# The order of the steps of sixteen interleaved transformer passes, and how each unit's mask gets in

## The diff under test

`ORDER` is another merge of the same lanes, and the bit tables choose another way in for some units. No function changes, nor the number of banks or buffers. Counted over the tables, ACT's copied units (`PRIMED`) are self max 9 to 4, self exp 27 to 25, cross max 16 to 18, cross exp 41 to 43, l2 max 8 to 7, l2 exp 10 to 8, in all 111 to 105. Units whose mask DVE adds (`ADDED`) are self 119 to 124, cross 112 to 110, l2 90 to 87, in all 321 both times. Capped units are 59 to 55. What is in no table falls to PE: in `l2` 89 to 99 units of both kinds, in `self` and `cross` 188 both times.

```diff
 ADDED = {
     "self": (
-        "10000001 11111111 11111111 11111111 11111110 11111111 11100111 11111111 "
+        "11001111 11110111 11111111 11111111 11111111 11111111 11101111 11111111 "
         "11111111 11111111 11111111 11111111 11111111 11111111 11111111 11111111"),
     "cross": (
-        "00001111 11111111 11101011 11111111 11111111 11001111 11111111 10100111 "
-        "11011111 11111111 11111111 11111111 11111111 11111111 01100111 11110111"),
+        "10001111 11111110 11101011 11111111 11111111 11001111 11111111 10100011 "
+        "11111111 11111111 11111111 11111111 10111111 01111111 01100111 11110111"),
     "l2": (
-        "11111111 00111111 00110110 11101111 00010110 10011111 01110101 11110111 "
-        "11111110 11111010 11010000 11110000 11111111 11111111 10111010 00000111"),
+        "11111111 00010111 00100110 11111111 00010110 00111111 01110101 11110111 "
+        "11111110 11111010 11010000 01110000 11111111 11111111 10111010 00000111"),
 }
 CAPPED = (
-    "00000011 00000000 01101111 00000110 11100100 11101110 11100000 11100000 "
-    "11111101 11101001 10101000 10000000 11111101 11101100 00000000 10110110")
+    "00000011 00000000 01001111 00000110 11100100 11101110 01100000 11100000 "
+    "11111101 11101001 10101000 10000000 11111101 11101100 00000000 10001010")
 PRIMED = {
     ("self", "max"): (
-        "01111110 00000000 00000000 00000000 00000001 00000000 00011000 00000000 "
+        "00110000 00001000 00000000 00000000 00000000 00000000 00010000 00000000 "
         "00000000 00000000 00000000 00000000 00000000 00000000 00000000 00000000"),
     ("self", "exp"): (
-        "00100000 00010000 00011110 00001000 00001000 00011110 00001100 00001000 "
-        "00000010 00000000 00000111 00000100 00001100 00001000 11101000 00000000"),
+        "00110000 00000000 00011110 00001000 00001000 00011110 00001100 00001000 "
+        "00000010 00000000 00000111 00000000 00001100 00001000 11001000 00000000"),
     ("cross", "max"): (
-        "11110000 00000000 00010100 00000000 00000000 00110000 00000000 01011000 "
-        "00100000 00000000 00000000 00000000 00000000 00000000 10011000 00001000"),
+        "01110000 00000001 00010100 00000000 00000000 00110000 00000000 01011100 "
+        "00000000 00000000 00000000 00000000 01000000 10000000 10011000 00001000"),
     ("cross", "exp"): (
-        "10001000 10000000 00001000 11011000 11111100 00001000 11111110 10000000 "
-        "11001010 01001000 00011000 00101000 10001000 00000000 11111000 00001000"),
+        "00001000 11000100 00001000 11011000 11111110 00001100 11111110 10000000 "
+        "01001010 01001000 00011000 00011000 10001000 00000000 11111000 00001000"),
     ("l2", "max"): (
-        "00000000 00000000 00000000 00010000 00000000 01100000 10000000 00001000 "
-        "00000000 00000000 00000000 00000000 00000000 00000000 01000000 11000000"),
+        "00000000 00000000 00000000 00000000 00000000 11000000 10000000 00001000 "
+        "00000000 00000000 00000000 00000000 00000000 00000000 00000000 11100000"),
     ("l2", "exp"): (
-        "11100000 00100000 00000000 01000000 00001000 00000000 00000000 00010000 "
-        "00000000 00000000 01000000 00000000 00000000 00000000 10000000 00001000"),
+        "11100000 00100000 00000000 01000000 00001000 00000000 00000000 00000000 "
+        "00000000 00000000 00000000 00000000 00000000 00000000 10000000 00000100"),
 }
...
 ORDER = (
-    "c0c0ssb0b0b0c0c0c0ssssb0c0b0c0c0p0c0b1b0b1b0c1p0b0b0b0p0ssb0c0b1c0c0b0ssc0b1p0c1c0t0p0p0c1c0t0c1c0c1"
-    "c0t0x0c1c1c1e0e0e0b0c2b1sst0ssb0e0b0w0c1b1ssw0e0b1c1e0c1e0b0b0w0e0c1c1sst1w0w0w0c1t1c0c0c0c1c1ssc2c0"
...
-    "tfxfeftfefefbfefwfefefwfefefwfwfwfwfcfcfcfcfcfcfbfcfcfcfcfcfcfcfcfcfcfcfcfcfcfcfcfcftftfeftftfefefef"
-    "wfefefwfefefwfwfwfwfcfcecfcfcfcfcfcfcfcfcfcfcfcf"
+    "b1b0c0b0b0c0ssc0b0c0b0c0b0b0p0b0ssc0c0c0p0c1b0c0c0ssc0c0b1c0c0x0t0b0x0t0b0c0e0c0b0c0ssssc1e0e0e0w0c1"
+    "t0c1b1t0b0b0c1e0c1e0w0e0ssb0w0b1c1ssw0c1sse0b0b1p1c1c1w0w0c0c1c0ssc2b0c1ssc0ssc1c0c1t1t1c0e1c0b2c1e1"
...
+    "wfefefcewfcewfwfwfcecfcfcecfcecfcepfcfcecfcfcecfbfcfcfpfpfcececfcfcfcfcecfcfcfcfbftftfceeftftfefefxf"
+    "wfefefefwfefefwfwfwfwfcfcdcfcfcfcfcfcfbfcfcfcfcfcfcfcfcfcfcfcfcfcfcftfcfcftfeftftfefefefwfefefwfefef"
+    "wfwfwfwfcfcfcfcfcfcfcfcfcfcecfcfcfcf"
 )
```

More of the change, by code:

```diff
@@ L159 @@
 ORDER = (
-    "c0c0ssb0b0b0c0c0c0ssssb0c0b0c0c0p0c0b1b0b1b0c1p0b0b0b0p0ssb0c0b1c0c0b0ssc0b1p0c1c0t0p0p0c1c0t0c1c0c1"
-    "c0t0x0c1c1c1e0e0e0b0c2b1sst0ssb0e0b0w0c1b1ssw0e0b1c1e0c1e0b0b0w0e0c1c1sst1w0w0w0c1t1c0c0c0c1c1ssc2c0"
-    "c1e1c0b1e1c2c0t1x1e1c0ssc2c0e1c0b2b2t1c0b1ssc2b1c0c0w1e1e1p0w1p0c0b1w1c0p0c0p0c0b1c0t0e1b1c2e1w1b2c0"
-    "b2t0c0w1x0c2w1c0c1b1c0t0b2e0ssc1c2c1b1e0e0e0ssc1sst0c2c2c2c2c1w0w0x0w0e0ssc2t2b1e0e0c1e0c2c1c2w0b1t2"
-    "w0b0w0c1c0c0b0c1ssc1c0c2c1e2c1e2c2c0c0c0x2b2c1c0b0e2e2w2t2b2b0t2c0c1c1c1c0c0x2c0c0c1e2c1b3w2c1c1t1w2"
@@ L165 @@
[L165 to L209, removed]
@@ L210 @@
-    "eacbc9eaeac9c9wabbc9c9wabbwacbcacat9t9cbbbcbcacbcbc9c9cacat9e9cae9cae9e9cbw9cabbcbbbcbt9cacacacacbe9"
-    "cbcacbbbtbtbe9cbw9bde9w9cbbae9caxbcaw9ebcatbebw9caebebwbtbcawbbaw9caxbcabaebebebebwbc9c9cawbbawbwbc9"
-    "cbcbc9cacbcacacac9cbcbcbc9c9c9c9c9cbcbcacacatacacbcbcac9c9tacbtatacbc9c9c9t9eacbt9eaeaeacbc9waeaeacb"
-    "waeaeacbwacbc9wac9e9wat9wacbcacacbt9cbe9e9e9b9b9w9w9e9e9cbe9e9w9cbbacbcbb9cbcaw9w9w9cbcbcatbb9c9tbc9"
-    "cacbcbcabac9cbcaebc9cac9tbcatbc9ebebebcawbebcawbwbc9ebcacaebbbc9ebc9cawbbcbdc9tawbcacawbc9cbbacbbata"
@@ L215 @@
-    "c9c9cbc9cac9cataxacbbbeaeatacbeaeawac9c9wawaeaeaeac9eac9cbwabbt9cbwacbcbc9wac9cacat9c9cbc9cat9bbcbcb"
-    "e9cae9cbcbt9cae9tbcbcbcae9w9e9e9w9tbe9bccbe9w9cacbw9w9cacaw9ebebebebtbcac9c9wbwbcatbc9cacac9ebcac9eb"
-    "ebebcac9wbwbc9wbcacacawbc9c9cbcbc9cbcabccacabcc9tacbcctabccccbcaeacacbtaccccccccbcccbcccccbcbccbc9ea"
-    "cceacbtacbcccbeawawaeacceacbcceacctcwacbtcccbceabdccbdcbwawabcwaecccececcbeccacbtcbccatcwccbxccbwcca"
-    "eccbcbxccawccaeccbececcatbwccbcbwcwctbcaccccbdbdcccacccabdc9bcccebcccccbebbdcabcbccccaccbebdccccccbd"
@@ L220 @@
-    "cctbtbcaebccccwbebbdccbcebbdbeccwbwbebccebbecctctcbeebccxcwbwbcdwbccececcbtccbececcbtcwcxccdcbcbcbcd"
-    "wcececwcececcdcdcdcbwccacdwccdwccbbdcccccbcbcccdcbcebecdcdcccecececccccccececdbccdcetdcececbbebccccd"
-    "cececctdcccdcecccccdbcceedcdccxdtdtetdedccededccwdededccwdwdedccedceteccbdcebdcexewdwdwdbecdcccdbdcd"
-    "ccxebecdceccbdeetexecccdeetebfeecdeeccbeccwecbxeweweeeeecdcceebecccdbetcbeccbeeecdtcwecdweccwecccecc"
-    "cdtcbeecbecdcecdcetcecbecdbfeccdceeccdwceccdcecdecwctdwccetdececwccdwcwccdedcdcetdedededccccbetdcepe"
@@ L225 @@
-    "wdcecececccewdwdededededcccecececewdpewdwdcccecdtecdccpececccecetecccdbccdcdxecccdeeccxececdcdcceecc"
-    "bcxecdcdeetecccccdtcbcxecdcccceetecdtccdwewexeweeecceecdeeeecccdbdwecdwebctcbdweecectccdecbdeccececd"
-    "cdwcbdcdwcecceecececcewccewccdwcwccececccccecdcdbfcccdcdtdcccccccdcetdcecccececccdcccdcdcccetdcccece"
-    "edtdccccedceedbebeedwdccceccededbewdceedcccccewdccedccwdbecewdtccccewdcdcdcecccctccdcctccdecbfcetcec"
-    "ceececcdwcceececwccecetewceccdteceeccewccdwcwccdceeetecdeecccccdtecceeeewecceeeeweeecccdcceebfwewecd"
@@ L230 @@
-    "cdwewecdcdtdcccececctdbfcccdcdcdcecccebfcctdcecfedededcececccfpececetdcececfcfedcecewdwdwdedededcfce"
-    "edcecfwdwdtececfwdtecdcfcfcdbdcdcecetebdcdxeeecfcfcdcdbfteeeeeeebdcfwecdweeecfeecccdbdcdeecfcdeebfwe"
-    "wetfwewebfcftfcdbfbfcfcecdcfcdefeftfcdefbfcecdtfefbfbfwfbfwfwfcdefcdefefefcdbfcdwfcdcdwftdwfcetdcfcf"
-    "cfcecfcdcdedcfcftdedcfcetdcecfbecfcfedwdbfcebecfedcfedceceedbecfcfcfwdwdedcfedcfwdwdpfcecfwdbecftftf"
-    "cecfcecftfceefceefefcdtfefxfwfwfcewfefefefcdefcewfwfbfwfcdcfcfcecececftecfcfcfcecdbfcfcfcdcdcetecfcf"
@@ L235 @@
-    "cfcfceceteeecfcdtecfeecfeeeecfcdcfcdcdbfcfcdcfcfcfcdcfcfcfcfweeewecftfwecfeeeecfcftfcftfeecdweweweef"
-    "tfefefefbfwfefefwfefefcewfcewfwfwfcecfcfcececfcfcfcepfcecfcfcepfbfcfcfcecfcecfcfcfcfcfcetfcfcfcftfce"
-    "tfxfeftfefefbfefwfefefwfefefwfwfwfwfcfcfcfcfcfcfbfcfcfcfcfcfcfcfcfcfcfcfcfcfcfcfcfcftftfeftftfefefef"
-    "wfefefwfefefwfwfwfwfcfcecfcfcfcfcfcfcfcfcfcfcfcf"
+    "b1b0c0b0b0c0ssc0b0c0b0c0b0b0p0b0ssc0c0c0p0c1b0c0c0ssc0c0b1c0c0x0t0b0x0t0b0c0e0c0b0c0ssssc1e0e0e0w0c1"
+    "t0c1b1t0b0b0c1e0c1e0w0e0ssb0w0b1c1ssw0c1sse0b0b1p1c1c1w0w0c0c1c0ssc2b0c1ssc0ssc1c0c1t1t1c0e1c0b2c1e1"
@@ new lines @@
+    "e1c0c2c2w1b2c0e1c2c1p0c0c0w1b1b1c1t1c0b1b1t1ssc0ssw1c0c0p0e1c0b1c0c2b1b2p0e1c0c2e1b1e1c0t0w1t0c0c0w1"
+    "b2w1c2c0ssc2e0b1e0c1e0c1b3sst0c1b1b1b2e0t0b1c1c2c2c2c2c1x0w0w0w0e0c2e0e0e0c1c1b1c2c2t2ssw0w0t2w0b0c1"
+    "c0c0b0ssc1c1c0e2c2c1c2t2e2c1b3c0b0x2c1c0c0c0b2e2e2w2t2c0c1c1c1c0c0x2c0c0c1b2e2c1w2c1b0w2t1c1c0x2c0p1"
+    "x2t1e2e2e2c1b2x1c0b2w2x1t1w2t1b3b2e1e1c0e1b2c0ssb2ssc0e1c2c0w2c0w1w1x1b2c0w1e1e1e1c2e1w1c0c2w1w1c0c1"
+    "c1c0c0c0t0ssc1c2c1b2c1c1t0c1c2c1c0e0c2c2c0c1c1c1c2c1b2c2b2c2c2e0b2c0c2c0c1t0t0c2e0e0c1c1b1w0e0e0c1c1"
@@ new lines @@
+    "ssw0e0c2e0c2w0w0b1p2w0c2c1w0c2c2b1p2c1c0t2c0b1c1t2c2b2c0c2c1e2c1c2c0b4b2e2e2c1t2t2e2c1c1c1c0w2t1x2w2"
```

(24 more changed lines are left out.)

44 lines of the change are left out of this document (added).

## The program it belongs to

```python
def _attention(v_in, k_in, q_in, mask, ...):            # self and cross: masks given as data
    energy = einsum('nqhd,nkhd->nhqk', q, k)
    energy = where(mask == 0, -1e+20, energy)
    attn = softmax(energy / sqrt(E), axis=-1)
    return einsum('nhqk,nkhd->nqhd', attn, v).reshape(N, Sq, E) @ Wo.T + bo
...
sa = _attention(x, x, x, tgt_mask, ...);  out = _layernorm(x + sa, ...)
ca = _attention(enc, enc, out, src_mask, ...);  out = _layernorm(out + ca, ...)
out = _layernorm(out + relu(out @ W1.T + b1) @ W2.T + b2, ...)
...
keep = (j >= i - 64) & (j < i + 65)                      # l2: a band
scores = where(keep, scores, -1e9);  probs = softmax(scores)
out = attn * gate + query * (1.0 - gate)                 # then a root-mean-square norm, less its mean
...
x = residual + attention(...);  return x + gelu(layer_norm(x) @ w1 + b1) @ w2 + b2   # l3
```

## The kernel as it stood

| | before |
|---|---|
| time, median of 3 runs (lowest, highest) | 2255.33 us (2251.93, 2264.89) |
| the profiled execution: its own time, its span | 2267.56 us, 2265.8 us |
| PE busy in the span | 2096.1 us (93%) |
| PE weight loads busy | 1545.7 us (68%) |
| DVE busy | 1581.5 us (70%) |
| ACT busy | 1318.5 us (58%) |
| POOL busy | 433.0 us (19%) |
| mean granted TensorE clock | 0.963 |
| chain that ended last, by engine | PE 53%, issue 23%, DVE 6%, ACT 6%, POOL 4% |

### Its profile

How to read it: one execution, slowest core, us unless ns; L and a number is a source line. 1 busy time by engine, 2 the same in 40 slices (tenths; PEclk the granted TensorE clock), 3 DMA queues, 4 the chain that set the end, 5 groups by cost and what they waited for, 6 DMA issues and landing times.

```text
span 2265.8 us, 51821 instructions
## 1 busy us (share of the span) xinstructions
PE 2096.1 (93%) x18057; PEld 1545.7 (68%) x18057; DVE 1581.5 (70%) x5035; ACT 1318.5 (58%) x2722; POOL 433.0 (19%) x800
## 2 busy tenths in 40 slices
...
DMA packets 163134, 160.73 MB, mean 71 GB/s; under 512 B 17984, under 2 KB 161600, under 8 KB 161856
## 3 DMA queue, kind: packets, MB, share of 16 engines
...
## 4 chain that ended last, share of the span: by engine, by line
PE 53%; issue 23%; DVE 6%; ACT 6%; POOL 4%; SPq 3%; DMA 3%; POOLq 2%; DVEq 0%; ACTq 0%
PE bank L1382 15%; PE bank L1372 11%; PE bank L1477 5%; PE bank L1415 5%; PE bank L1439 5%; ACT probs L1018 4%; PE bank L1393 3%; PE bank L1363 2%; DVE neg_max L1250 2%; PE bank L1599 2%; SPq L761 2%; DMA query_stack<-max_rows 1%; DVE bank L1245 1%; POOL rstd L860 1%; POOL resid L870 1%
## 5 line engine op out<-in xcount | busy, mean ns | idle before, releaser
L1018 ACT ACTIVATE probs<-bank 128x512 f32<-128x512 f32 (+1 forms) x1280 | 637.9, 593 | 205.3 <-PE bank L1439 202.2
L1250 DVE TENSOR_REDUCE neg_max<-bank 128x2 f32<-128x512 f32 (+1 forms) x638 | 386.2, 667 | 72.6 <-PE bank L1415 71.0
L1382 PE MATMUL bank<-par,hidden_t 128*128 128x256 f32 x1792 | 426.5, 388 | 6.9 <-ACT hidden_t L952 4.2
L1245 DVE CUSTOM_DVE_ANT_0 bank<-bank,neg 128x256 f32<-128x256 f32 x924 | 359.6, 460 | 63.1 <-PE bank L1415 61.4
L1382 PEld LDWEIGHTS bank<-par,hidden_t 128*128 128x128 f32 x1792 | 335.4, 192 | 67.3 <-ACT hidden_t L952 8.6
L1372 PE MATMUL bank<-tok_t,par 128*128 128x256 f32 x1408 | 340.3, 392 | 3.7 <-ACT tok_t L952 2.3
L1372 PEld LDWEIGHTS bank<-tok_t,par 128*128 128x128 f32 x1408 | 263.8, 194 | 48.7 <-ACT tok_t L952 7.1
L1477 PE MATMUL bank<-probs,values 128*17 128x256 f32 x4096 | 273.2, 393 | 7.9 <-ACT probs L1018 7.5
L1439 PE MATMUL bank<-query_stack,key_stack 50*128 50x256 f32 x2048 | 257.2, 341 | 18.6 <-DMA query_stack<-max_rows 8.5
L1415 PE MATMUL bank<-key_stack,query_stack 48*128 48x256 f32 x2048 | 220.9, 315 | 55.7 <-issue 27.2
L1439 PEld LDWEIGHTS bank<-query_stack,key_stack 50*128 50x128 f32 x2048 | 173.5, 193 | 103.6 <-issue 36.1
(11 more groups left out here) (165 smaller groups left out, 3042.9 us busy)
## 6 DMA issues: line engine op xcount, KB each, us to landing
...
key_stack<-key_pieces SPq DMA_DIRECT2D x384, 128.0 KB, 3.1
...
```

The lines of the kernel that those rows point to most:

```text
L1018: a_.activation(probs[:, n % PROB_BUFS, i, :, 0:width(l)], bank[:, :, 0:width(l)], ACT.Exp, scale=SCALE[l]).then_inc(exped, 1)
L1245: last = v.tensor_tensor_reduce(bank[:, t, 0:k], bank[:, t, 0:k], mask_for_max(b, l)[:, t, 0:k], -1.0, LARGEST, ALU.add, ALU.min, neg_max[ ...
L1250: v.tensor_reduce(neg_max[:, n % HALVES, :, i, h], bank[:, :, 0:k], AX.X, ALU.max, negate=True).then_inc(maxed, 1)
L1382: last = pe.matmul(bank[:, t, :], src[:, t * P:(t + 1) * P], weight, start=(t == 0 and n == 0), stop=(n == len(parts) - 1), skip_group_che ...
```

## Measured

Run time went up by 0.54%.

| | before | after |
|---|---|---|
| median of all runs (lowest, highest) | 2262.35 us, 7 runs (2251.93, 2265.14) | 2274.3 us, 7 runs (2270.02, 2279.43) |
| ratio to before, 95% interval | | 1.0054 [1.0032, 1.0076] |
| profiled execution: time, span | 2267.56, 2265.8 us | 2279.43, 2277.6 us |
| PE busy, PE idle (span less busy) | 2096.1, 169.7 us | 2104.8, 172.8 us |
| DVE, ACT busy | 1581.5, 1318.5 us | 1576.5, 1313.4 us |

The change makes the kernel slower by 12 us. The median of before, 2255.33 us from the three runs that the prediction started from, is 2262.35 us over seven. Both profiled executions lie about 5 us over the median of their kernel, so what they differ by, 11.9 us, matches the measured difference.

The account below looks back on a forecast made before the run. PE was taken to bound the kernel, busy 2096.1 of 2265.8 us. The new order saves 16 us of its idle time and the masks take back 6.7: 9 us less, 2246 us, range 2226 to 2268.

Parts of the forecast that it names:

- the term of the idle time: PE's 170 us of idle over the whole kernel: the new order saves about a tenth, 16 us.
- the short waits: 109 us of PE idle between the first 57 and last 113 us, in waits under a microsecond, movable by order alone.
- The masks: Ten l2 units move to PE at 0.67 us each, so PE gets about 6.7 us more, directly on the path.
- ACT's copies: ACT loses six units, 12 mask copies at 0.55 or 0.46 us, about 6 us, not directly on the path.
- DVE's caps: DVE loses four capped units, 8 instructions at 0.53 us, 4.2 us, not directly on the path.
- The end: Last 113 us, 41 us of PE idle: the samples' last layers are dependent steps, so most of it stays.
- The rival: At PE's waits, order helps only on paper; 6.7 us masks plus 8 us bank waits, 2270 us; slower by over 0.5%: 0.20.

## Review

### Why the prediction was wrong

**The main cause.** The new order of the first 160 steps makes PE wait more in the first 130 us: the 600th matmul starts at 129.2 us and not at 112.0, PE's idle time up to it is 39.8 us and was 25.6, and the lag is carried through the span. With only those steps put into the old kernel it took 2284.1 us against 2262.7, ratio 1.0094 [1.0059, 1.0129]; with only those steps put back in the changed kernel the ratio to before fell from 1.0054 [1.0032, 1.0076] to 1.0018 [0.9998, 1.0039]. These last two intervals overlap a little, so the cause rests mainly on the first of the two measurements. That the new opening costs 21 us ahead of the old rest and 7 (2274.3 against 2267.3 us) ahead of the new one was not explained.

**The step that failed** is the term of the idle time: the prediction took it that the new order would save about a tenth of PE's 170 us, 16 us, and that order alone can move the short waits spread over the 2,096 us in the middle. Over the span the idle time rose by 3.1 us. (These waits were not all under a microsecond, as it said: of their 108 us, 32 lie in 21 waits of over 1 us, up to 2.8.) Behind the opening the forecast had the right sign and was too large: idle fell from 144.2 to 133.0 us, and in the six profiled kernels with the new order behind the 160th step it was 133.0 to 139.7 us against 144.2 and 149.2 us in the two with the old order there. But the opening gave back 14.2 us. The prediction read that 20 of PE's first 57 us were idle, and its sum has no term for that stretch getting worse. The diff gave reason for one without a run: its first line has two context loads ahead of the first features, the first parameter group's load later, sample 0's split of the l2 keys (which needs that group) ahead of its mask turn, and sample 1's first splits behind sample 0's first exponentials. In the first 60 us one sample has little beside it to cover such swaps; which of them costs what was not separated.

The forecast also started from 2255.33 us, the median of three runs, where seven gave 2262.35. So 7 of the 28 us between the 2246 us forecast and the 2274.3 us measured are the starting point, and 21 are the change's own 9 us less forecast and 12 us more measured.

**The masks** had the right sign and a price somewhat high. Ten more units on PE were forecast at 6.7 us, and the sum of the two rows rose by 6.7 (59.9 to 66.6 us). But the two rows overlap in time: counting overlaps once, PE was busy with the band's mask matmuls for 45.0 and then 50.0 us, 5.0 us more. ACT's copies fell by 5.9 us (forecast about 6), DVE's caps by 5.0 (forecast 4.2), and neither moved the end, as forecast.

**The end** was right: "most of the idle at the end stays". The last 500 matmuls take 118.8 us before and 119.4 after, with PE idle for 41.6 and 41.9 of them.

**The rival** named in the prediction, new waits for banks and the masks at full cost, gave 2270 us, 14.7 us over its starting point, and was nearest to the 12.0 us measured. Its waits came from elsewhere: among PE's longest new ones are 6.4 us on the turned mask, behind ACT held 12.0 us for a parameter group (6.9 before), 7.3 us for the pieces of a maximum (1.5 before), and 4.1 us for a setup product that stands two steps behind what it needs.

**The clock is not the main cause.** PE stood at 1.2 GHz for 75.1 us up to the 600th matmul after the change and for 54.6 before. But with sample 1's splits moved forward it stood there for 34.1 us only and was still 14.3 us late. The Trainium skill, "TensorE: Matmul & The Clock Gate", section "What's actually happening", has the array's clock at 1.2 GHz when PE was idle and at 2.4 when it was busy; most traces here agree (0.66 to 0.76 granted in the first 112 us, where PE waits), but the one with sample 1's splits forward does not: 1.00 was granted in its first 30 us, of which PE was busy for 13.3. The level differed from run to run; the wait for the turned mask was 6.5 us in that trace and 6.4 after the change.

**What stays open.** No single wait was shown to carry the loss. Unblocking ACT took 6 us off the lag at the 600th matmul (17.2 to 11.1) and nothing off the time (2279.0 us); restoring the first 57 steps took 8 us off the lag and nothing off the time (2277.6 us, with runs from 2272 to 2288); restoring steps 58 to 160 took nothing off either. Why the time ignores these 6 to 8 us was not found; lags come from one profiled execution per kernel and times from medians. Nor is it settled whether the rest of the new order wins anything: in five of the six profiles that have it the stretch behind the 600th matmul took 2147.6 to 2149.7 us and in the sixth 2155.8, against 2153.8 before, but the median of the kernel with the first 160 steps of before and the new order behind them is 4.6 us over before, with an interval of the ratio, [0.9998, 1.0039], that holds 1.
